# One list order per engine for the whole kernel, two half FFNs behind attention, and five kinds of work on GpSimd

**Profile.** How to read it: one execution, slowest core, us unless ns; L and a number is a source line. 1 busy time by engine, 2 the same in 40 slices (tenths; PEclk the granted TensorE clock), 3 DMA queues, 4 the chain that set the end, 5 groups by cost and what they waited for, 6 DMA issues and landing times.

```text
span 1670.2 us, 33828 instructions
## 1 busy us (share of the span) xinstructions
PE 1461.0 (87%) x12464; PEld 1092.8 (65%) x12464; DVE 1163.6 (70%) x2497; ACT 799.0 (48%) x1721; POOL 650.5 (39%) x774
## 2 busy tenths in 40 slices
PE   5667899799899899989899987827999999999998
PEld 3544676587676677776777756516686776766775
DVE  5898778767776776777777757668678687695211
ACT  2554666666556665666655644313243344232211
POOL 4555444334443353443344413313543533342211
PEclk7777999999999999999999989867999999999999
DMA  5433122212312222312112230360010000100000
GB/s 184 119 110 90 42 64 73 69 52 65 89 44 72 64 61 62 83 52 77 52 55 75 67 114 26 132 220 1 7 33 7 33 14 1 39 14 1 14 13 14
DMA packets 94221, 100.34 MB, mean 60 GB/s; under 512 B 11565, under 2 KB 76672, under 8 KB 94056
## 3 DMA queue, kind: packets, MB, share of 16 engines
q1 hardware_dynamic: 92818, 98.10, 19.9%
q10 hardware_dynamic: 1238, 0.07, 0.1%
HBM read 78.70 MB, written 19.43 MB: 59 GB/s over the span
## 4 chain that ended last, share of the span: by engine, by line
PE 55%; DVE 28%; issue 8%; ACT 6%; POOL 2%; DMA 1%; DVEq 0%; SPq 0%; ACTq 0%; POOLq 0%
PE ps L1633 11%; PE ps L1814 7%; PE ps L1648 6%; PE ps L1698 6%; PE ps L1833 4%; PE ps L1593 3%; PE ps L1686 3%; PE ps L1619 3%; DVE xraw L1429 2%; PE ps L1713 2%; DVE nmax L1333 2%; DVE ptl L1325 2%; PE ps L1751 2%; PE ps L1596 1%; ACT Pe L1111 1%
## 5 line engine op out<-in xcount | busy, mean ns | idle before, releaser
L1333 DVE TENSOR_REDUCE nmax<-ps 128x1 f32<-128x384 f32 (+3 forms) x352 | 224.1, 637 | 180.0 <-PE ps L1689 178.6
L1101 ACT ACTIVATE pth<-ps 128x512 f16<-128x512 f32 (+1 forms) x352 | 198.2, 563 | 217.2 <-PE ps L1698 216.8
L1111 ACT ACTIVATE Pe<-ps,nmax 128x256 f32<-128x256 f32 (+3 forms) x512 | 253.2, 535 | 93.1 <-DVE nmax L1333 90.7
L1325 DVE TENSOR_TENSOR ptl<-ps,pth 128x512 f16<-128x512 f32 (+1 forms) x352 | 223.9, 636 | 31.7 <-ACT pth L1101 29.8
L1698 PE MATMUL ps<-identf,Pe 128*128 128x128 f32 x1280 | 210.1, 285 | 20.2 <-DVE ptl L1325 19.6
L1698 PEld LDWEIGHTS ps<-identf,Pe 128*128 128x128 f32 x1280 | 141.4, 147 | 51.8 <-issue 28.1
L1005 POOL TENSOR_TENSOR int1l<-prod,int1h 128x256 f16<-128x256 f32 x112 | 93.4, 840 | 170.5 <-ACT int1h L1189 170.4
L1686 PE MATMUL ps<-kT,qT 128*128 128x256 f16 (+3 forms) x512 | 143.4, 313 | 10.7 <-ACT Pe L1111 9.2
L944 POOL TENSOR_TENSOR int0l<-prod,int0h 128x256 f16<-128x256 f32 (+1 forms) x88 | 61.6, 701 | 172.1 <-ACT int0h L1085 172.1
L1814 PE MATMUL ps<-x3h,w1gh 128*128 128x256 f16 x448 | 122.5, 273 | 4.2 <-DVE prod L1499 4.1
L1814 PE MATMUL ps<-x3l,w1gh 128*128 128x256 f16 x448 | 122.4, 273 | 0.0
(11 more groups left out here) (236 smaller groups left out, 3986.6 us busy)
## 6 DMA issues: line engine op xcount, KB each, us to landing
xr<-in_x SPq DMA_DIRECT2D x16, 256.0 KB, 4.6
x_dram<-xr SPq DMA_DIRECT2D x16, 256.0 KB, 2.1
x2a<-x_dram SPq DMA_DIRECT2D x4, 1024.0 KB, 5.0
x<-x_dram SPq DMA_DIRECT2D x4, 1024.0 KB, 5.1
out<-x SPq DMA_DIRECT2D x16, 256.0 KB, 2.0
vq<-in_q1g SPq DMA_DIRECT2D x28, 128.0 KB, 2.1
vz<-in_z1g SPq DMA_DIRECT2D x28, 128.0 KB, 2.9
vs<-in_s1g SPq DMA_DIRECT2D x28, 128.0 KB, 3.3
```

What stands on the lines that cost most here:

```text
L1101: act.activation(pth[:, v % 3, 0:g * w], ps[:, 2 + v % 2, 0:g * w], ACT.Copy).then_inc(sem("pth"), 1)
L1111: ins = act.activation(Pe[:, s % 2, x * w:(x + 1) * w], ps[:, s % 2, x * w:(x + 1) * w], ACT.Exp, bias=nmax[:, s % 4, x:x + 1])
L1325: dve.tensor_tensor(ptl[:, v % 3, 0:g * w], ps[:, 2 + v % 2, 0:g * w], pth[:, v % 3, 0:g * w], ALU.subtract).then_inc(sem("ptl"), 1)
L1333: dve.tensor_reduce(nmax[:, s % 4, 0:g], ps[:, s % 2, 0:g * w].rearrange("p (g w) -> p g w", g=g), AX, ALU.max, negate=True).then_inc(sem( ...
```

**Starting point.**

| what | value |
|---|---|
| median of 3 runs | 1675.72 us (1671.81 to 1676.27) |
| the profiled execution | 1672.02 us, of which the span from first to last instruction is 1670.2 us |
| instructions in the span | 33828 |
| mean granted TensorE clock | 0.944 of full speed |
| busy in the span | TensorE 1461.0, VectorE 1163.6, ScalarE 799.0, GpSimd 650.5 us |

**Computes.**

```
x = layernorm(x + attention0(x))   # 32 heads of 16, 8 key/value heads, RoPE, causal
x = layernorm(x + ffn0(x))         # 512 -> 1376 -> 512, 4-bit weights, gate*sigmoid(gate)*up
x = layernorm(x + hydra1(x))       # x + up(a*h0 + (1-a)*H(H(h0)) + h0), h0 = gelu(down(x)), 512 -> 128
x = layernorm(x + ffn1(x))         # 512 -> 1792 -> 512, 4-bit weights, silu(gate)*up
```

**Patch.**

- `Plan` and its slots go; `Stream` now holds every step of the kernel, with a duration and a rank for each, and writes one order per engine. It assigns the three work banks (5, 6, 7) while it places. Attention's steps have the number of their unit as rank; FFN 0's halves have the ranks of FFN0_AT; Hydra and FFN 1 have 390 to 420.
- Tiles run in the order TILE: tiles 0 and 1 of batch 3 stand ahead of tiles 2 and 3 of batch 2. The guards of the q, k and v buffers follow (`q_after`, `k_after`, `v_after`).
- Half FFNs 6 and 7 get ranks of 400 to 440.
- Hydra's first way-in, its constants and most of its small weights are placed in the memory of attention's projection weights, and wait only for the last staging transposition; the larger weights (weights_b) wait for the last pv.
- x1, x2 and x2_sum, the scaling of attention's output (attn) and k_lo are done by GpSimd. osum and rinv get two buffers.
- Gate/up jobs are cut in 4 pieces instead of 2, down jobs in 11 instead of 5, the projection in 6 instead of 3, wo in 4 instead of 2, FFN 1's down jobs in 14 instead of 3.
- Chunks of FFN 0's weights have ranks 2 apart (they stood 7/4 of a slot apart), those of FFN 1's 3 apart (3.5).

The core of the diff (the code that builds the same instructions as before under the new names is left out):

```diff
-def units_of_batch():
-
-    out = []
-    for i in range(NI):
-        w = (i + 1) * P
-        g = 512 // w
-        out += [(i, w, h, g) for h in range(0, NH, g)]
-    return out
-
-
-UNITS = units_of_batch()
-NU = len(UNITS)
-NUNIT = NB * NU
...
+TILE = [(0, 0), (0, 1), (0, 2), (0, 3), (1, 0), (1, 1), (1, 2), (1, 3),
+        (2, 0), (2, 1), (3, 0), (3, 1), (2, 2), (2, 3), (3, 2), (3, 3)]
+ORDER = {x: t for t, x in enumerate(TILE)}
+
+
+
+def units_of_tile(t):
+
+    i = TILE[t][1]
+    w = (i + 1) * P
+    g = 512 // w
+    return [(t, i, w, h, g) for h in range(0, NH, g)]
+
+
+UNITS = [u for t in range(NT) for u in units_of_tile(t)]
...
+def q_after(t):
+
+    old = [x for x in range(t) if TILE[x][1] == TILE[t][1]]
+    return END[old[-1]] if old else 0
+
+
+def k_after(t):
+
+    b, i = TILE[t]
+    n = 0
+    for x in range(t):
+        c, j = TILE[x]
+        if c != b and k_slot(c, j) == k_slot(b, i):
+            n = max(n, max(END[y] for y in range(t) if TILE[y][0] == c and TILE[y][1] >= j))
+    return n
+
+
+def v_after(t):
+
+    b, _ = TILE[t]
+    return max([END[x] for x in range(t) if TILE[x][0] == b - 2], default=0)
...
+GU_PIECES, DOWN_STEP, PROJ_PIECES, WO_PIECES = 4, 3, 6, 4
+DOWN_PIECES = -(-3 * NJ // DOWN_STEP)
+DOWN1_PIECES = NJ1
...
+            A("SP", "w0", c, 3000, [("deq", c - 2)] if c >= 2 else [], r - 6)
+            A("DVE", "deq", c, 1500 if n == HW else 1200, [("w0", c)], r)
+            A("POOL", "deq_w", c, 1600 if n == HW else 1230, [("deq", c), ("w0_lo", c - 2) if c >= 2 else None], r)
+            A("ACT", "w0_hi", c, 780 if n == HW else 600, [("deq_w", c)], r)
+            A("POOL", "w0_lo", c, 1600 if n == HW else 1230, [("w0_hi", c)], r)
...
+            A("SP", "w1c", c, 3000, [("w1_lo", c - 2) if c >= 2 else ("w0_lo", NC0 - 1)], r - 6)
+            A("POOL", "w1_q", c, 1950, [("w1c", c)], r)
+            A("ACT", "w1_hi", c, 420, [("w1_q", c), ("w1s", c - 1) if c else None], r)
+            A("POOL", "w1_lo", c, 720, [("w1_hi", c)], r)
+            A("SP", "w1s", c, 2500, [("w1_lo", c)], r)
...
+        A("PE", "xT", t, 440, [("x_load", t) if t >= RING else None, ("proj", t - 1, PROJ_PIECES - 1) if t else None], r, takes=1)
+        A("ACT", "xte", t, 620, [("xT", t), ("proj", t - 1, PROJ_PIECES - 1) if t else None], r, frees=("xT", t))
+        e = self.pieces("proj", t, PROJ_PIECES, 860, [("xte", t)], r, takes=2)
+        A("DVE", "qk_c", t, 820, [e, ("q_lo", t - 1) if t else None, ("k_lo", t - 1) if t else None], r)
+        A("DVE", "qk_s", t, 960, [("qk_c", t)], r, chain="qk_c")
+        n = v_after(t)
+        A("DVE", "v", t, 640, [("qk_s", t), ("pv", n - 1) if n else None], r, chain="qk_c", frees=("proj", t))
+        A("POOL", "qk", t, 2000, [("qk_s", t)], r)
+        A("ACT", "st_hi", t, 1950, [("qk", t), ("tk1", t - 1) if t else None], r)
+        A("POOL", "q_lo", t, 2200, [("st_hi", t)], r)
+        A("POOL", "k_lo", t, 1500, [("st_hi", t)], r, chain="q_lo")
+        for kind in STAGE:
+            A("PE", kind, t, 440, [("q_lo", t), ("k_lo", t)], r, chain="stage", takes=1)
+            n = (q_after if kind in ("tq0", "tq1") else k_after)(t)
+            A("ACT" if kind in ("tq0", "tk0") else "DVE", "e" + kind, t, 1020 if kind in ("tq0", "tk0") else 680,
...
+        A("PE", "score", u, 0.42 * c + 55 * g, need + [("exp", u - 2) if u >= 2 else None], u)
+        A("DVE", "nmax", u, 150 + 1.07 * c, [("score", u), ("exp", u - 4) if u >= 4 else None], u - 1)
+        A("ACT", "exp", u, 200 * g + 0.75 * c, [("nmax", u), ("ptr", u - 2) if u >= 2 else None], u - 1)
+        A("PE", "ptr", u, 110 * c // P, [("exp", u), ("ptl", u - 2) if u >= 2 else None], u + 2.1)
+        A("ACT", "pth", u, 170 + 0.84 * c, [("ptr", u), ("pv", u - 3) if u >= 3 else None], u)
+        A("DVE", "ptl", u, 150 + 1.07 * c, [("pth", u)], u)
+        q = group_of(u)
+        new = h % OG == 0
+        A("PE", "pv", u, 52 * (i + 1) * g, [("ptl", u), ("out", q - 1) if new and q else None], u + 4.2)
+        if ends_group(u):
+            A("DVE", "out", q, 620, [("pv", u), ("attn", q - 2) if q >= 2 else None], u)
+            A("POOL", "attn", q, 500, [("out", q), ("atr", t - 2) if q % NOG == 0 and t >= 2 else None], u)
+
+    def way_out(self, t):
...
+        A, r = self.add, END[t] + 5
+        A("PE", "atr", t, 440, [("attn", NOG * t + NOG - 1)], r, takes=1)
+        A("ACT", "ate", t, 610, [("atr", t), ("wo", t - 1, WO_PIECES - 1) if t else None], r, frees=("atr", t))
+        e = self.pieces("wo", t, WO_PIECES, 860, [("ate", t)], r)
+        A("DVE", "x1_sum", t, 690, [e], r, frees=("wo", t))
+        A("DVE", "bn1", t, 1100, [("x1_sum", t), ("x1", t - 2) if t >= 2 else None], r)
+        A("POOL", "x1", t, 1500, [("bn1", t)], r - 4)
...
+        r0, r1 = FFN0_AT[h]
+        soon = r0 - 20
+        for t in (2 * h, 2 * h + 1):
+            A("PE", "ftr", t, 440, [("x1", t), ("gu", (h - 1, NJ - 3), 0) if h else None], r0, takes=1)
+            A("ACT", "fxh", t, 600, [("ftr", t), ("gu", (h - 1, NJ - 1), GU_PIECES - 1) if h else None], soon)
+            A("DVE", "fxl", t, 690, [("fxh", t)], soon, frees=("ftr", t))
+        for j in range(NJ):
+            n = NJ * h + j
+            r = r0 + (r1 - r0) * j / (NJ + 5)
+            e = self.pieces("gu", (h, j), GU_PIECES, 660, [("fxl", 2 * h + 1), ("w0_lo", NC0 - 1) if h == 0 else None, ("down", 2 * h - 1, 0) if h and j >= 2 else None], r)
+            A("ACT", "f0_sg", n, 390, [e, ("f0_prod", n - 2) if n >= 2 else None], min(r, 330) - 20)
+            A("DVE", "f0_m", n, 420, [("f0_sg", n)], min(r, 330) - 20)
+            A("DVE", "f0_prod", n, 420, [("f0_m", n), ("f0_hi", n - 2) if n >= 2 else None, ("f0_lo", n - 2) if n >= 2 else None],
+              min(r, 330) - 20, frees=("gu", (h, j)))
+            A("ACT", "f0_hi", n, 420, [("f0_prod", n), ("down", 2 * h - 1, DOWN_PIECES - 1) if h else None], min(r, 330) - 20)
+            A("POOL", "f0_lo", n, 720, [("f0_hi", n)], min(r, 330) - 20)
+        for x in (0, 1):
+            t = 2 * h + x
+            r = r0 + (r1 - r0) * (NJ + 2.5 * x) / (NJ + 5)
+            last = NJ * (h + 1) - 1
+            e = self.pieces("down", t, DOWN_PIECES, 640, [("f0_lo", last - 1)], r, late=[("f0_lo", last)])
+            soon = min(r, 330) - 10
+            A("ACT", "y16", t, 600, [e, ("x2_sum", t - 2) if t >= 2 else None], soon, frees=("down", t))
+            A("POOL", "x2_sum", t, 1400, [("y16", t), ("x1", t)], soon - 4)
+            A("DVE", "bn2", t, 1100, [("x2_sum", t), ("x2", t - 2) if t >= 2 else None], soon)
+            A("POOL", "x2", t, 1500, [("bn2", t)], soon - 4)
+            A("SP", "x2_store", t, 2500, [("x2", t)], soon)
...
+        stored = [("x2_store", ORDER[l, s]) for l in range(NB)]
+        A("SP", "x2a", s, 5000, stored + ([("c1_tr", (s - 1, l)) for l in range(NB)] if s else [("tk1", NT - 1)]), R0)
         if s == 0:
-            A("SP", "weights", 0, 12000, [("x2a", 0)], 0)
-            A("DVE", "consts_a", 0, 700, [("weights", 0)], 0)
-            A("ACT", "c_exp", 0, 2000, [("consts_a", 0), ("xmid", 0)], 0)
-            A("DVE", "consts_b", 0, 800, [("c_exp", 0)], 0)
-            new = [name for name in self.steps if name[0] == "x2_store"]
+            A("SP", "weights_a", 0, 9000, [("x2a", 0)], R0)
+            A("DVE", "consts_a", 0, 300, [("weights_a", 0)], R0)
+            A("ACT", "c_exp", 0, 600, [("consts_a", 0)], R0)
+            A("DVE", "consts_b", 0, 800, [("c_exp", 0)], R0)
+            A("SP", "weights_b", 0, 6000, [("pv", NUNIT - 1)], R0)
+            A("DVE", "consts_c", 0, 700, [("weights_b", 0)], R0)
...
+            over = [("pv", NUNIT - 1), ("out", NOG * NT - 1)] if q == 0 else []
+            A("PE", "in", q, 5200, over + [("h_u", q - 1) if q else None, ("xmid", s), ("x3l", (s - 2, 3)) if s > 1 and p == 0 else None], R5)
...
+            A("SP", "w1_load", "g", 30000, [("gu", (NHB - 1, NJ - 1), GU_PIECES - 1), ("w1s", NC1 - 1)], fill)
+            A("SP", "w1_load", "d", 30000, [("w1_load", "g"), ("x2_sum", NT - 1)], fill)
...
+        def choose(e, t):
+
+            taken = set()
+            for x in sorted((x for x in ready[e] if when[x] <= t), key=rank):
+                if x not in self.takes:
+                    return x, None
+                s = banks_for(x, t, taken)
+                if s:
+                    return x, s
+                if self.takes[x] == 2:
+                    taken |= {5, 6}
+            return None
+
...
+RANK = {-1: 390, 0: 400, 0.5: 405, 1: 410, 2: 420}
+SLACK, GAP, SP_ISSUE = 150, 0, 1300
+START_AT = {"PE": 5100, "ACT": 6400, "DVE": 12600, "POOL": 5100, "SP": 15000}
+CH0_AT = [-2 + 2 * c for c in range(NC0)]
+CH1_AT = [CH0_AT[-1] + 6 + 3 * c for c in range(NC1)]
+IN_AT = [-20, -10] + [FIRST[t] - 24 for t in range(2, NT)]
+FFN0_AT = [(40, 100), (100, 140), (140, 185), (190, 235), (235, 270), (270, 330), (400, 420), (420, 440)]
...
+            if kind in ("x1", "x2"):
```

(35 more changed lines are left out.)

1070 lines of the change are left out of this document (414 added, 656 removed).

**Forecast.** TensorE bounds attention after 200 us, VectorE the start, a dependent Hydra chain the gap; 47 + 19 + 4 + 12 = 82 us off gives about 1592 us, range 1555 to 1638.

**Outcome.** Run time went down by 3.1%.

| | median us (runs) | ratio to before, 95% | span, profiled | attention ends | gap to the first FFN1 matmul | behind it |
|---|---|---|---|---|---|---|
| before | 1674.43 (4) | | 1670.2 | 986.3 | 160.5 | 523.4 |
| changed | 1621.86 (4) | 0.9688 [0.9661, 0.9716] | 1624.0 | 939.4 | 150.2 | 534.4 |

The account below looks back on a forecast made before the run.

Parts of the forecast that it names:

- Half FFNs: Attention: one more half FFN moved behind it takes 43.3 us of TensorE away, ending attention 47 us earlier.
- First way-in: Between attention and FFN1: 23 us saved before Hydra's first matmul, chain behind it 4 longer; worth 19 us (10 to 24).
- Within 3 us: Sign at attention's end: the first Hydra matmul starts within 3 us behind attention's last product.
- GpSimd: VectorE work moved to GpSimd: 4 us gained in the first 200 us (-5 to 15), nothing in the second part.
- Rival 3: In the gap, GpSimd's added work blocks VectorE through the shared port lock: 1602 us, within the forecast's near range (0.50).
- List order: Attention from 200 us: one order per engine and finer filler raise TensorE's packing from 92.0% to 93.5%, 12 us (-33 to 38).
- rival 2: Attention: near-perfect packing of 97%, another 26 us, and the start gains 10: 1556 us; chance 0.15.
- rival 4: Attention: the fixed order stalls TensorE, kernel slower; decides once attention ends at 1005 (84.4% packing); chance 0.07.
- The gap: From attention's end to FFN1's first matmul: 142 us, TensorE 85% busy at a clock over 0.9.
- 524 us behind it unchanged: Sign for the last part: from the second FFN's first matmul on, the time stays 524 us.
- The x3 load: In the gap: its data arrives just when needed, at about 126 us; without that cover it costs up to 12 us.
- rival 1: Attention packs no better, start gains nothing, TensorE's queue or x3 load replaces the gap's chain: 1618 to 1634 us; chance 0.24.

Follow-up runs that it names:

- e2: Changed kernel with the seventh half FFN ranked into attention again, one half behind it instead of two: 1649.2 us, ratio 0.9867 to before.
- e3: Changed kernel with the first Hydra step's way in placed behind the last attention unit again: 1648.9 us, ratio 0.9854 to before.
- e4: Changed kernel with all of GpSimd's new work back on VectorE: 1651.9 us, ratio 0.9886 to before.
- e10: e6 with all of GpSimd's new work back on VectorE: 1580.0 us, ratio 0.9450 to before.
- e7: e1 with the norms and sums of the last four tiles back on VectorE: 1578.7 us, ratio 0.9430 to before.
- e8: Changed kernel with moved half, way in and GpSimd's new work all undone, prices as changed: 1687.3 us, ratio 1.0068 to before.
- e1: Changed kernel with the list told a w1 chunk's load takes 6.0 us instead of 3.0: 1576.2 us, ratio 0.9425 to before.
- e6: e1 with Hydra's steps also priced in the list as the trace has them: 1552.4 us, ratio 0.9269 to before.

**Why the prediction came out as it did.**

**Half FFNs: 47 us forecast, 27 measured (e2; 23 by the profiled spans).** The reason was right, the size was not. The step "one half is 11 x 24 and 2 x 33" priced a rank as if nothing could run ahead of it. Ready filler goes into any hole, and 186 of 264 gate matmuls did; the holes were the reason why packing and this term weren't independent.

**First way-in: 19 forecast; the gap gives 18.2 in e3.** Right, with its parts: in e3 Hydra's first matmul stands 24.5 us behind attention and the chain behind it is 5.0 shorter, where the step had 23 less 4. "Within 3 us" was right too (1.3). That undoing it also costs attention 6 us was not seen: it is busy time for the same instructions at a slightly lower clock, and why the clock is lower wasn't pursued.

**GpSimd: 4 forecast, 30 (e4) and 27.6 at true prices (e10).** The worst of the terms. Of e10's 29.5 us in attention, the start has 11.8, within its range of -5 to 15. The other 17.7 belong to the second part: 6.7 of idle time, 5.7 of work that no longer fits behind, and 5.3 of busy time; there the step said "I price it there at nothing". What TensorE waits for in those 6.7 us wasn't singled out. Rival 3 (the lock) didn't decide: e7 shows nothing to be had from the norms. VectorE's first product of Hydra's convolution did take 3.21 us where it was 1.36, but beside a product of that convolution that GpSimd had before as well. By the lock of the Trainium skill ("SBUF — State Buffer", Terms) each microsecond moved could have come back. The five groups moved were 102.5 us of VectorE in the kernel before, as forecast; its busy time fell by 81.9 (1163.6 to 1081.7), so at most some 21 us came back as longer operations, over the whole kernel.

**List order: 12 forecast.** The packing came out as forecast, 93.5%, by luck, as two errors cancel: e8 shows that the list at its own prices packed no better than the slots (92.4%), e1 that at a true chunk price it packs 98.0%. My range went to 97% (rival 2) and to rival 4, the fixed order that stalls an engine behind a wrong place. Rival 4's mechanism is what the trace shows, on GpSimd in place of TensorE, and by itself it did make the kernel slower (e8). I named 150 ns of slack as its place, and didn't set the list's prices beside the trace's durations, though both were in hand.

**The gap: 142 forecast, 150.2 measured; "524 us behind it unchanged": 534.4.** From Hydra's first matmul to FFN1's it is 148.9 us, where the prediction went from 135.4 to 139: its correction of +4 should have been +13.5. Both stretches rest in part on Hydra's prices. e6 takes 4.7 and 20.6 us from them; e2's one half less takes 3.8. The x3 load and the w1 loads did not end last, as held; a load that the prediction did not name is on the chain, weights_b, from 939.6 to 945.4, but Hydra's own input is ready only 1 us later. TensorE was 74% busy in the gap at clock 0.85, not 85% at over 0.9, the moved half being smaller.

So of the sum of 82, 70 was put on the three moves, which are worth 65 together (1687.3 less 1621.9, e8), with the half too dear and GpSimd too cheap; and 12 on the list, which in itself cost 11 (1687.3 against 1676.0, timed side by side in e8). That term is the one that failed: the order was taken to be as good as TensorE's holes allow, and the price of a chunk's load wasn't checked. The time lies at rival 1's 1618, but not for its reason: attention did pack better, and neither TensorE's queue nor the x3 load took the chain's place. Undone one at a time, the three sum to 84 us by the medians and not 65: what each is worth depends on the others.
